# Folding the read products of a delta-rule recurrence on GpSimd before VectorE sums them

### What is the reference?

```python
def step(carry, x):
    vec, St = carry
    ...
    pred = jnp.einsum('bhij,bhi->bhj', St, kt)
    delta = vt - pred
    S_new = at[..., None, None] * St + bt[..., None, None] * (kt[..., :, None] * delta[..., None, :])
    read = jnp.einsum('bhij,bhi->bhj', S_new, qt)      # 8 products for each (b, h, j)
    return ((vec_new, S_new), (vec_new, read))
...
m = _rmsnorm(reads, rms_m_w).reshape(b, s, D)
```

### What does the change do?

After the odd products GpSimd adds, in place, the upper four of each eight to the lower four (1,024 additions on each partition), and signals only then. VectorE's sum of the odd steps has four addends in place of eight, in all chunks but the last. In the middle fills three pieces of VectorE's work move one pair later: the odd sum from m = 2 to 3, the even sum from 4 to 5, the dots of the next chunk from 5 to 6.

```diff
@@ GpSimd, reads_odd
-                reads_times(ch, 1, 0, NM, NM * p + 1)
+                reads_times(ch, 1, 0, NM, NM * p + 1, s["odd_products"])
+                pool.wait_ge(s["odd_products"], c + 1)
+                products = PQ[1][:, :, :, 0:HD].rearrange("q m l i -> q (m l) i")
+                g.tensor_tensor(products[:, :, 0:HD // 2], products[:, :, 0:HD // 2], products[:, :, HD // 2:HD], ADD)\
+                    .then_inc(s["reads"], 1)
@@ VectorE, reads_reduce
+                addends = PQ[x][:, m0:m1, :, 0:HD // 2] if x and c < NC - 1 else PQ[x][:, m0:m1, :, :]
                 ins = v.tensor_reduce(R[:, x, m0:m1, :].rearrange("q m l -> q (m l)"),
-                                      PQ[x][:, m0:m1, :, :].rearrange("q m l i -> q (m l) i"), AX.X, ADD)
+                                      addends.rearrange("q m l i -> q (m l) i"), AX.X, ADD)
@@ VectorE, middle_fill
                 elif m == 2:
                     x_scale(nxt)
+                elif m == 3:
                     reads_reduce(prv, 1)
-                elif m == 4:
+                elif m == 5:
                     reads_reduce(prv, 0)
-                elif m == 5:
+                elif m == 6:
                     pair_dots(nxt)
```

More of the change, by code:

```diff
@@ L162, in build @@
         names = ("ln_mean ln_var n_high ln_stats ln_aggr ln_std ln_rstd xn_ready pj_done pj_evac f_evac n_ready f_ready sc_ready "
-                 "rc_done sq_ready ss_ready st_ready ri_ready prepb cq_ready reads_early rotated prod pred delta outer decay state gs "
+                 "rc_done sq_ready ss_ready st_ready ri_ready prepb cq_ready reads_early odd_products rotated prod pred delta outer decay state gs "
                  "vprod vec vec_out kb vr_set reads rd_red rsq rms_sum rms_sd rms_inv vsq fin_m fin_v vsd vinv v2 sm outsum out_ready "
```

### Where does the old version spend its time?

The page is one execution under the profiler, slowest core; times in us unless marked ns, Lnnn a source line. Parts: engine busy times, 40 slices in busy tenths (PEclk is TensorE's granted clock), DMA queues, the critical chain, the costliest instruction groups (busy, mean ns, idle before and its releaser), DMA issues.

```text
span 516.6 us, 6055 instructions
## 1 busy us (share of the span) xinstructions
PE 378.2 (73%) x1313; PEld 227.8 (44%) x1313; DVE 450.1 (87%) x1720; ACT 248.1 (48%) x494; POOL 362.7 (70%) x290
## 2 busy tenths in 40 slices
PE   6978449745986799878987887789878385484635
PEld 2433226324634363736453634464546172253534
DVE  4834938956699999999999999999999999999984
ACT  2364463366249554765486548644564125143232
POOL 2360144828986996689869976998699759923961
PEclk9998868966888589668978898689878555585575
DMA  5165408400742193208440764075407410401233
GB/s 128 39 91 60 89 5 182 89 6 1 166 103 43 34 218 84 41 28 175 115 82 20 166 136 78 0 159 131 89 1 163 92 22 1 102 0 22 56 84 86
DMA packets 152171, 41.16 MB, mean 80 GB/s; under 512 B 135299, under 2 KB 150083, under 8 KB 152134
## 3 DMA queue, kind: packets, MB, share of 16 engines
q1 hardware_dynamic: 149358, 39.92, 37.2%
q10 hardware_dynamic: 2776, 0.85, 1.2%
HBM read 21.36 MB, written 18.09 MB: 76 GB/s over the span
## 4 chain that ended last, share of the span: by engine, by line
DVE 48%; PE 16%; POOL 15%; ACT 8%; issue 6%; DMA 3%; SPq 3%; POOLq 0%; DVEq 0%; ACTq 0%
DVE R L1250 7%; DVE MP L1370 6%; DVE S L1392 5%; DVE D_B L1375 5%; DVE D_B L1382 5%; POOL PQ L578 4%; DVE VP L1333 4%; PE PJ L1599 3%; DVE D_B L1340 3%; PE PJ L1611 3%; DVE S L1400 3%; PE GATE_B L1637 2%; DVE D_B L1183 2%; DMA LB<-ZR 2%; DVE HID L1210 2%
## 5 line engine op out<-in xcount | busy, mean ns | idle before, releaser
L1599 PE MATMUL PJ<-XC,w_tap 128*128 128x512 f32 x192 | 92.0, 625 | 4.2 <-ACT XC L845 3.9
L578 POOL TENSOR_TENSOR PQ<-S,Q 128x2048 f32<-128x2048 f32 (+4 forms) x25 | 73.8, 2975 | 3.5 <-DVE S L1400 3.4
L1599 PEld LDWEIGHTS PJ<-XC,w_tap 128*128 128x128 f32 x192 | 38.1, 201 | 49.4 <-issue 42.9
L1392 DVE SCALAR_TENSOR_TENSOR S<-S,GA,D_B 128x64 f32<-128x64 f32 x256 | 59.2, 272 | 0.0
L1333 DVE TENSOR_TENSOR VP<-LB,D_B 128x48 f32<-128x48 f32 x256 | 57.9, 226 | 0.0
L1370 DVE TENSOR_TENSOR MP<-S,K_B 128x256 f32<-128x256 f32 x128 | 53.6, 419 | 4.1
L1382 DVE TENSOR_TENSOR D_B<-K_B,DT 128x256 f32<-128x256 f32 x128 | 54.1, 423 | 1.4
L1375 DVE TENSOR_REDUCE D_B<-MP 128x32 f32<-128x256 f32 x128 | 53.4, 417 | 0.0
L1340 DVE TENSOR_REDUCE D_B<-VP 128x16 f32<-128x48 f32 x256 | 51.6, 202 | 0.0
L1611 PE MATMUL PJ<-YA,w_rot 128*128 128x512 f32 x32 | 26.1, 964 | 31.3 <-ACT RET L901 29.6
L1666 PE MATMUL UP_B<-w_gu,XQT 128*128 128x352 f32 x64 | 30.4, 560 | 25.0 <-DVE HID L1210 22.1
(11 more groups left out here) (234 smaller groups left out, 941.3 us busy)
## 6 DMA issues: line engine op xcount, KB each, us to landing
z_scratch<-ZR SPq DMA_DIRECT2D x7, 768.0 KB, 4.8
LB<-z_scratch SPq DMA_DIRECT2D x7, 768.0 KB, 6.6
OC<-reads_scratch SPq DMA_DIRECT2D x16, 256.0 KB, 3.3
qk_scratch<-ZQ SPq DMA_DIRECT2D x7, 512.0 KB, 3.8
LB<-qk_scratch SPq DMA_DIRECT2D x7, 512.0 KB, 4.5
v_scratch<-ZV SPq DMA_DIRECT2D x8, 256.0 KB, 3.4
LB<-v_scratch SPq DMA_DIRECT2D x8, 256.0 KB, 3.8
reads_scratch<-VH SPq DMA_DIRECT2D x8, 256.0 KB, 3.6
```

What stands on the lines that cost most here:

```text
L578: g.tensor_tensor(PQ[x][:, m0:m1, :, 0:HD].rearrange("q m (h j) i -> q (m h) j i", j=HD), S[:, slot:slot + n].rearrange("q m h j i -> q (m ...
L1392: ins = v.scalar_tensor_tensor(S[:, new, hl].rearrange("q j i -> q (j i)"), S[:, slot, hl].rearrange("q j i -> q (j i)"), GA[p][:, hl, m:m ...
L1599: ins = mm(o, w_tap[:, TAP_OF[u], j, :], XC[:, :, j:j + CT], start=(j == 0), stop=(j == TAPS - 1))
```

### What were the times without the change?

| | before |
|---|---|
| time, median of 3 runs | 518.08 us (513.6 to 521.62) |
| the profiled execution | 518.36 us, span 516.6 us |
| VectorE (DVE) busy | 450.1 us, 87% |
| TensorE (PE) busy | 378.2 us, 73% |
| GpSimd (POOL) busy | 362.7 us, 70% |
| ScalarE (ACT) busy | 248.1 us, 48% |

### What was predicted before the run?

VectorE was taken to bound the middle chunks: seven shorter sums give back 8 us, new waits for later products cost 5, so 3 to 4 us gained, from 518.1 to 514.5 us, 8 times in 10 between 508.5 and 520.5.

### What happened to the run time?

New time over old: 1.0276, so slower.

The changed kernel took 531.41 us (median of 4 runs, 530.68 to 533.95) against 517.63 us for the kernel before beside it. The ratio is 1.0276 with a 95% interval of 1.0233 to 1.0319: slower by about 14 us. The profiled execution has a span of 530.0 us against 516.6.

The account below looks back on a forecast made before the run.

Parts of the forecast that it names:

- the costs of the operations: VectorE's odd sum with half the addends takes about 1.15 us; GpSimd's fold takes 2.36 us, plus about 0.1 wait.
- the later dots: Dots one pair later put YA about 1.8 us later: 2.5 us new wait in each of two chunks, 5 together.
- the move just covers the fold: VectorE's odd sum moves one pair, about 2.7 us, later; its addends are ready about 2.5 us later.
- The other side: YA's delay reaches every chunk's start through SG and ZR, 2.5 us in six chunks, 15 us: 525 us; chance 0.04.

### Why was the prediction wrong?

It forecast 514.5 us, a gain of 3 to 4 us; the change costs 14 us, from 517.6 to 531.4.

**The main cause.** The dots of the next chunk (a VectorE operation of 0.7 us for which GpSimd waits in its ordered queue) come one pair later, 2.3 us, on a path that the fold has already made 2.4 us longer. Between one chunk's odd products and the next one's, work goes round a loop: GpSimd's products and preparation, its operation `YA`, ScalarE, TensorE, ScalarE's rounding, GpSimd's quantization and `ZR`, and the next products. In the chunk that starts at 338 us in the kernel before, this loop took 51.4 us and VectorE's own chunk 52.7, without a wait for products or `SG`, so VectorE set the pace there. With the fold (2.4 us) and a wait for the dots of 2.75 us in place of 1.50 (1.25 us) it takes 55.3 us, and VectorE's waits for `SG` (ScalarE's activation, by which it multiplies in its fills) went from 2.7 to 22.6 us. With the dots alone put back one pair, the fold and the later sums left in, the kernel took 518.9 us and the loop 52.9 us. With the fold in, the sums at their old pairs and the dots later it took 529.8 us and the loop 55.3 us. TensorE did not slow the loop: from `YA` to the next odd products it took 27.6 us before and 27.8 after in that chunk.

The dots can't run ahead of the loop, since VectorE comes to them only behind work that waits for the same chunk's products. In the changed kernel the products and the fold delay GpSimd's scaled input (`XH`), ScalarE makes an `SG` behind that, and VectorE's even sum and one more pair stand between this `SG` and the dots. From the start of the odd products to GpSimd's use of the dots it was 17.9 us before and 21.6 after, and 19.3 with the dots alone put back.

**Right: the costs of the operations.** The prediction gave the shorter sum 1.15 us and the fold about 2.4 us. They measured 1.215 and 2.356 us, and the seven sums are 7.3 us shorter.

**Right in kind, wrong in reach: the later dots.** The prediction named the path from the dots through `YA` to the next chunk's odd products. It put `YA` 1.8 us later, counted 2.5 us of new waits in each of two chunks, 5 us together, and said that the others keep about a microsecond of slack. In the three middle chunks that start near 231, 285 and 338 us, `YA` began 29.3, 28.3 and 28.4 us after the chunk's start; in the changed kernel 33.4, 33.3 and 35.6. That is 4 to 7 us later. The step that failed is that the delay was taken once, against a VectorE that keeps its pace. A late `YA` makes the next chunk's products and first `SG` late, VectorE waits there ahead of the dots, and they come later again: VectorE's waits for `SG` rose by 19.9 us, not by 5. What had to be compared is the loop's length with VectorE's 52.7 us a chunk, and there was little over a microsecond between them. Even that was spent by the shorter sum: VectorE's own chunk becomes about 51.6 us by it (an estimate, 52.7 less the 1.05 that the sum is shorter), so the loop of 52.9 us sets the pace with the dots put back too, and no saving shows there.

Two sums of that step don't come out as written. Two pairs in 5.1 us are 2.55 us a pair and not 2.7, and 1.8 us of later products with VectorE 1.1 us earlier are 2.9 us of wait and not 2.5. Neither decides the outcome.

**Wrong: "the move just covers the fold".** It covers the fold for the sum alone, where VectorE's waits fell from 5.5 to 3.5 us. But the old places covered something else: at m = 2 and m = 4 the sums ran while `SG` was on its way. In the changed kernel they stand behind the multiplications by `SG` of m = 3 and m = 5, and VectorE idles there, 2.36 and 1.05 us in the chunk at 344 us. With the order turned round inside these two fills, everything else as changed, the kernel took 519.4 us. That helps in the same way as the earlier dots, since VectorE reaches the dots sooner: GpSimd has them 19.4 us after the products start in place of 21.6, and waits 5.2 us for them in all, against 16.5 with the change. The place of the sums alone isn't the cause: with the old places and late dots the loss was nearly whole (529.8 us), and with the later places and the dots put back it was gone (518.9 us).

**Not the cause: the fold's own time.** The same additions in the same place of GpSimd's queue, into a tile that nobody reads, made the kernel before take 521.5 us, about 3 us or 0.6% more, for 16.5 us of work. GpSimd's waits for the dots took most of it (14.3 us before, 2.2 with the extra work). The three moves without a fold cost 6 us (525.8 us). The two together cost 14 with the shorter sums in, more than 3 and 6. That each uses up the same slack of the loop fits this, but no run shows how the 14 us divide.

**The other side.** The prediction's strongest way to a slower kernel was this mechanism, `YA`'s delay reaching every chunk's start through `SG` and `ZR`, at 525 us. It gave a kernel slower by over 2% a chance of 4%, and 525 us isn't even that. The mechanism was right, its 15 us of waits were too few (19.9 for `SG` alone), and the chance was far too low. The profile before had the sign: the chain that ended last already ran from `YA` to the odd products, and reached the odd sum just as VectorE did.

**Not the cause: a shared port.** The products took GpSimd 4,527 ns with the fold in the kernel and 4,525 before, and VectorE's even sum 2,546 ns in both. The Trainium skill, in "Perfetto Trace Analysis", section "Optimizing Scalar/DVE Operations", warns that moving work between GpSimd and VectorE might not help, because the two share a read port. The outcome agrees with the warning but the trace not with its reason here: of GpSimd's and VectorE's groups of seven or more instructions that both kernels have, none became slower by over 1%, and what was lost is in waits.

**What stays open.** The nine kernels were told apart by their medians and one trace each; single executions of a kernel lie some 8 us apart (the kernel before: 513.7 to 522.1 us in one set). So the order between 518.9, 519.4 and 521.5 us isn't settled, and no gain of the fold over the kernel before is shown: the best of these has a ratio of 0.9968 with an interval up to 1.0009. The traces of the fold with all pieces at their old pairs (517.3 us) and of the sums ahead (513.5 us) are of the fastest of ten executions each, so their waits may be less than those of the median executions. The loops are read in one chunk of each trace, and neighbouring rounds can differ by about 2 us.

### What carries over to other kernels?

Before work is moved to an engine with a lower busy share, close the loop that this engine's queue makes with the others from one iteration to the next, add the new work and every wait in it, and compare the sum with the period of the busiest engine, less what the change spares it: here 51.4 against 52.7 us left 1.3 us, and the change needed 3.7. Ask of every wait whether what it waits for hangs on the same loop, as the dots did; such a wait need not shrink when work is put ahead of it. GpSimd's went from 14.3 to 16.5 us with the fold and the moves, and to 2.2 us where the same additions were put in without moving anything. A small operation that another engine waits for in order is placed by that wait, not by what is convenient in its own queue. A piece of work that stands ahead of a wait may be hiding it, and moving it behind the wait can cost its own length again (519.4 against 531.4 us here, with the dots late; with the dots early the sums behind the wait cost nothing, 518.9 against 523.4).

### What did the runs show of the hardware?

Nothing in the durations was unexpected. The fold reads the upper and the lower four of every eight elements, writes the lower four, and took GpSimd 2,356 ns; its operation of 1,024 elements on `ZR` took 2,362 in the kernel before. VectorE's sum went from 2,260 ns with 2,048 addends to 1,215 with 1,024, so by estimate about 0.17 us of it doesn't shrink with the addends (1,215 less the difference of 1,045).
